# Layer 0's stencil in units of 4 channels on sixteen 32x32 tiles of TensorE

### Which function is being tuned?

```python
# x: (8, 192, 128, 128) float32
x = x + _L0_conv_ref(_gn(x), ...)     # layer 0: the change acts here
x = x + _L1_conv_ref(_gn(x), ...)     # layer 1: untouched

def _dffn(x, w_in, w_dw, fft_w, w_out):          # DIM 192, HID 510, PS 2
    h = jnp.einsum('bchw,oc->bohw', x, w_in[:, :, 0, 0])
    hp = h.reshape(B, hid, H // PS, PS, W // PS, PS).transpose(0, 1, 2, 4, 3, 5)
    fr = jnp.fft.rfft2(hp) * fft_w
    hp = jnp.fft.irfft2(fr, s=(PS, PS))
    h = hp.transpose(0, 1, 2, 4, 3, 5).reshape(B, hid, H, W)
    d = lax.conv_general_dilated(h, w_dw, window_strides=(1, 1), padding=((1, 1), (1, 1)),
                                 dimension_numbers=('NCHW', 'OIHW', 'NCHW'), feature_group_count=hid)
    x1, x2 = (d[:, :hid], d[:, hid:])            # two outputs ("sides") of 510 channels
    g = jax.nn.gelu(x1, approximate=False) * x2
    return jnp.einsum('bchw,oc->bohw', g, w_out[:, :, 0, 0])
```

### Which lines change?

A stencil unit is now 4 channels (32 partitions of `pa`, 32 columns of `mats`) where it was 8, and one `conv` call handles one side: 2 x 4 x 4 matmuls on sixteen 32x32 tiles, with column group j taking unit 4n + j and row group i writing bank i. Both sides use the same four banks in turn: side 1 waits for the gelus of side 0, and side 0 for the gates of the round before. A product, or a projection (the third cut in two), stands behind each of the eight rounds of a step. The gather of `gq` takes every fourth partition and is issued in halves; VectorE does the third residual part of a step at the start of the step after, and its store moves one step later. The number of gelu, gate and evacuation instructions is unchanged, and so are the bytes of each transfer.

```diff
-        ps_cv = [[ctx.enter_context(nc.psum_tensor(f"ps_cv{s}{i}", [P, UNIT], F32)) for i in range(2)] for s in range(2)]
+        ps_cv = [ctx.enter_context(nc.psum_tensor(f"ps_cv{i}", [P, UNIT], F32)) for i in range(4)]
...
-                    sp.wait_ge(gate_done, b * QUADS + t * 8 + (4 * c + 4 + SEED))
-                    sp.sem_inc(turn, 1)
-                    sp.wait_ge(out_done, b * OUT + (0 if static(t, 0, 1) else t * 3 - 3) + SEED)
-                    n = W if tail else UNIT
-                    for pos in range(2 if tail else 4):
-                        for j in range(2):
-                            lo = Q * j + 16 * pos
-                            sp.dma_start(gp[q][:, 2 * c + j, pos, 0:n], gq[lo:lo + 16, c, :, 0:n]).then_inc(g_in[c], 16)
+                    w = W if tail else UNIT
+                    for n in range(2):
+                        sp.wait_ge(gate_done, b * ROUNDS + t * 4 + (2 * c + n + 1 + SEED))
+                        sp.sem_inc(turn, 1)
+                        if n == 0:
+                            sp.wait_ge(out_done, b * OUT + (0 if static(t, 0, 1) else t * 3 - 3) + SEED)
+                        for pos in range(2 if tail else 4):
+                            sp.dma_start(gp[q][:, 2 * c + n, pos, 0:w], gq[pos:P:4, c, 4 * n:4 * n + 4, 0:w]).then_inc(g_in[c], 16)
...
                 def image(b, last):
                     def step(t, q):
                         more = not (last and static(t, T - 1))
-                        load_residual(b, t, q, first=static(t, 0))
                         gather_gates(b, t, q, 0)
                         if more:
                             spread_patches(b, t + 1, 0)
-                        if not static(t, 0):
-                            store(b, t - 1, 1 - q, first=static(t, 1))
+                        if not static(t, 0, 1):
+                            store(b, t - 2, q, first=static(t, 2))
+                        load_residual(b, t, q, first=static(t, 0))
                         gather_gates(b, t, q, 1)
                         if more:
                             spread_patches(b, t + 1, 1)
@@ -383,13 +384,14 @@
                             load_x(b, t + 3, 1 - q)
 
                     def tail():
-                        load_residual(b, T, 0, rows=1)
                         for c in range(2):
                             gather_gates(b, T, 0, c, tail=True)
+                        store(b, T - 2, 0)
+                        load_residual(b, T, 0, rows=1)
                         store(b, T - 1, 1)
                         store(b, T, 0, rows=1)
 
-                    loop_steps(sp, step, tail, peeled=4)
+                    loop_steps(sp, step, tail, peeled=4, head=4)
 
...
-                def conv(b, t, c, quad, tail=False):
-
-                    if quad == 0:
+                def conv(b, t, c, n, side, tail=False):
+
+                    k = 2 * side + c
+                    if n == 0 and side == 0:
                         pe.wait_ge(edge_done[c], b * (T + 1) + t + (1 + SEED))
-                    n = W if tail else UNIT
+                    if n == 0 and not tail:
+                        pe.wait_ge(pa_in[k], b * (SET * T) + t * SET + SET)
+
+                    if side:
+                        pe.wait_ge(gelu_done, b * ROUNDS + (t * 4 + 2 * c + n + 1) + SEED)
+                    else:
+                        pe.wait_ge(gate_done, b * ROUNDS + (t * 4 + 2 * c + n) + SEED)
+                    pe.sem_inc(pe_turn, 1)
+                    w = W if tail else UNIT
                     rows = range(1 if tail else 2)
-                    for side in range(2):
-                        k = 2 * side + c
-                        if quad == 0 and not tail:
-                            pe.wait_ge(pa_in[k], b * (SET * T) + t * SET + SET)
-
-                        pe.wait_ge(gate_done if side else gelu_done, b * QUADS + (t * 8 + 4 * c + quad) + SEED)
-                        pe.sem_inc(pe_turn, 1)
-                        for dr in rows:
-                            for i in range(2):
-                                for j in range(2):
-                                    u = 2 * quad + j
-                                    mm = nc.tensor.matmul(ps_cv[side][i][Q * j:Q * j + Q, 0:n], mats[Q * i:Q * i + Q, dr, 8 * k + u, :],
-                                                          pa[Q * i:Q * i + Q, k, u, dr * W:dr * W + n],
-                                                          start=(dr == 0), stop=(dr == rows[-1]), skip_group_check=True)
-                        mm.then_inc(conv_done[side], 1)
-
-                def project(b, t, q, part, tail=False):
+                    for dr in rows:
+                        for j in range(4):
+                            for i in range(4):
+                                u = 4 * n + j
+                                mm = nc.tensor.matmul(ps_cv[i][B * j:B * j + B, 0:w], mats[B * i:B * i + B, dr, 8 * k + u, :],
+                                                      pa[B * i:B * i + B, k, u, dr * W:dr * W + w],
+                                                      start=(dr == 0), stop=(dr == rows[-1]), skip_group_check=True)
+                    mm.then_inc(conv_done[side], 1)
+
+                def project(b, t, q, part, tail=False, los=range(2)):
 
 
                     if part == 0:
                         for c in range(2):
                             pe.wait_ge(g_in[c], b * GIN + t * SET + ((SET // 2 if tail else SET) + 16))
                     i = (1 if part else 0) if tail else part
-                    pe.wait_ge(added, b * OUT + (t * 3 + i - 1) + SEED)
+                    if los[0] == 0:
+                        pe.wait_ge(added, b * OUT + (t * 3 + i - 1) + SEED)
                     out = ps_out[(q + i) % 2]
...
-                    for lo in range(2):
+                    for lo in los:
...
-                    mm.then_inc(out_done, 1)
+                    if los[-1] == 1:
+                        mm.then_inc(out_done, 1)
...
-                        for quad in range(4):
-                            conv(b, t, 0, quad)
-                            if more:
-                                product(b, t + 1, 1 - q, (0, 2, 1, 3)[quad])
-                        for quad in range(4):
-                            conv(b, t, 1, quad)
-                            if quad < 3 and not static(t, 0):
-                                project(b, t - 1, 1 - q, quad)
+                        for n in range(2):
+                            for side in range(2):
+                                conv(b, t, 0, n, side)
+                                if more:
+                                    product(b, t + 1, 1 - q, (0, 2, 1, 3)[2 * n + side])
+                        for n in range(2):
+                            for side in range(2):
+                                conv(b, t, 1, n, side)
+                                if not static(t, 0):
+                                    project(b, t - 1, 1 - q, side if n == 0 else 2, los=range(side, side + 1) if n else range(2))
 
...
-                def gelu(b, t, c, quad, tail=False):
-
-                    n = W if tail else UNIT
-                    if quad == 0:
+                def gelu(b, t, c, n, tail=False):
+
+                    w = W if tail else UNIT
+                    if n == 0:
                         act.wait_ge(g_in[c], b * GIN + t * SET + 16)
-                    act.wait_ge(conv_done[0], b * QUADS + (t * 8 + 4 * c + quad + 1) + SEED)
-                    for i in range(2):
-                        ins = nc.scalar.activation(gq[:, c, 2 * quad + i, 0:n], ps_cv[0][i][:, 0:n], ACT.Gelu)
+                    act.wait_ge(conv_done[0], b * ROUNDS + (t * 4 + 2 * c + n + 1) + SEED)
+                    for i in range(4):
+                        ins = nc.scalar.activation(gq[:, c, 4 * n + i, 0:w], ps_cv[i][:, 0:w], ACT.Gelu)
                     ins.then_inc(gelu_done, 1)
...
-                        for quad in range(4):
-                            gelu(b, t, 0, quad)
-                            if quad == 3:
-                                edge(b, t + 1, 0)
-                            if more:
-                                evacuate(b, t + 1, (0, 2, 1, 3)[quad])
-                        for quad in range(4):
-                            gelu(b, t, 1, quad)
+                        for n in range(2):
+                            gelu(b, t, 0, n)
+                            for side in range(2):
+                                if n and side:
+                                    edge(b, t + 1, 0)
+                                if more:
+                                    evacuate(b, t + 1, (0, 2, 1, 3)[2 * n + side])
+                        for n in range(2):
+                            gelu(b, t, 1, n)
                         edge(b, t + 1, 1)
...
-                    last = nc.vector.tensor_tensor(mats[:, dr, :, 16 * pos:16 * pos + 16].rearrange("p k (s c) -> p k s c", s=2),
```

(112 more changed lines are left out.)

### What does the profiler show before the change?

How to read it: one execution, slowest core, us unless ns; L and a number is a source line. 1 busy time by engine, 2 the same in 40 slices (tenths; PEclk the granted TensorE clock), 3 DMA queues, 4 the chain that set the end, 5 groups by cost and what they waited for, 6 DMA issues and landing times. The chain is left out here.

```text
span 8680.7 us, 145457 instructions
## 1 busy us (share of the span) xinstructions
PE 7187.9 (83%) x52926; PEld 3884.8 (45%) x52926; DVE 2851.1 (33%) x4866; ACT 2264.3 (26%) x4814; POOL 0.2 (0%) x4
## 2 busy tenths in 40 slices
PE   0299999989989989999999998996664888865877
PEld 0155545545545545554554555553122556544222
DVE  7522222222222222222222222221006676652444
ACT  0123222322322222222222232231113334332000
POOL 0000000000000000000000000000000000000000
PEclk9999999999999999999999999997777999987888
DMA  8688878878878878878887887887972443442999
GB/s 322 201 207 214 207 181 212 215 178 211 214 180 212 212 182 208 211 187 207 213 212 180 212 215 183 215 218 187 254 212 50 108 117 78 112 104 68 343 343 338
DMA packets 1285664, 1719.57 MB, mean 198 GB/s; under 512 B 204317, under 2 KB 1128526, under 8 KB 1237070
## 3 DMA queue, kind: packets, MB, share of 16 engines
q1 hardware_dynamic: 1261774, 1589.49, 70.4%
q10 hardware_dynamic: 23552, 125.85, 4.2%
HBM read 601.99 MB, written 293.86 MB: 103 GB/s over the span
## 5 line engine op out<-in xcount | busy, mean ns | idle before, releaser
L451 PE MATMUL ps_cv<-pa,mats 64*64 64x260 f32 x33792 | 2161.9, 388 | 339.4 <-DMA pa<-ha 225.1
L451 PEld LDWEIGHTS ps_cv<-pa,mats 64*64 64x64 f32 x33792 | 1217.8, 135 | 1400.4 <-issue 1035.1
L638 DVE TENSOR_TENSOR gq<-ps_cv,gq 128x260 f32<-128x260 f32 (+1 forms) x2176 | 804.4, 411 | 3144.5 <-PE ps_cv L451 2494.3
L474 PE MATMUL ps_out<-gp,wout 128*128 128x256 f32 (+1 forms) x8448 | 1480.1, 383 | 19.6 <-DMA gp<-gq 19.6
L474 PEld LDWEIGHTS ps_out<-gp,wout 128*128 128x128 f32 (+1 forms) x8448 | 1093.3, 164 | 395.9 <-issue 165.7
L546 ACT ACTIVATE gq<-ps_cv 128x260 f32<-128x260 f32 (+1 forms) x2176 | 700.1, 378 | 1997.4 <-PE ps_cv L451 1938.5
L428 PE MATMUL ps_in<-xs,wcur 128*128 128x512 f32 x2048 | 1107.9, 664 | 51.1 <-DVE bcur L680 25.8
L523 ACT ACTIVATE ha<-ps_in,bcur 128x512 f32<-128x512 f32 x1024 | 650.2, 688 | 1882.9 <-PE ps_in L431 1517.0
L910 PE MATMUL ps_o<-oc,w 96*96 96x512 f32 x1024 | 533.8, 683 | 141.4 <-DMA oc<-cat_scratch 105.0
L652 DVE TENSOR_TENSOR xr<-ps_out,xr 128x512 f32<-128x512 f32 (+2 forms) x400 | 270.8, 677 | 1095.4 <-PE ps_out L474 1095.4
L428 PEld LDWEIGHTS ps_in<-xs,wcur 128*128 128x128 f32 x2048 | 363.4, 198 | 558.6 <-issue 507.0
(11 more groups left out here) (146 smaller groups left out, 3723.4 us busy)
## 6 DMA issues: line engine op xcount, KB each, us to landing
pa<-ha SPq DMA_DIRECT2D x2048, 130.0 KB, 3.2
gp<-gq SPq DMA_DIRECT2D x2048, 130.0 KB, 3.3
pa<-ha SPq DMA_DIRECT2D x2048, 129.5 KB, 3.1
st_x<-x SPq DMA_DIRECT2D x32, 3072.0 KB, 12.4
yin<-y_scratch SPq DMA_DIRECT2D x64, 1536.0 KB, 9.0
oy<-y_scratch SPq DMA_DIRECT2D x64, 1536.0 KB, 14.7
out<-oo ACTq DMA_DIRECT2D x64, 1536.0 KB, 14.2
xs<-x SPq DMA_DIRECT2D x128, 512.0 KB, 3.7
```

The costliest lines, as they stand in the source:

```text
L451: mm = nc.tensor.matmul(ps_cv[side][i][Q * j:Q * j + Q, 0:n], mats[Q * i:Q * i + Q, dr, 8 * k + u, :], pa[Q * i:Q * i + Q, k, u, dr * W:dr ...
L474: mm = nc.tensor.matmul(out[at, lo * n:(lo + 1) * n].rearrange("p (r qy w) -> p r qy w", qy=1 if tail else 2, w=PC), wout[:, a, P:P + Q] i ...
L638: ins = nc.vector.tensor_tensor(g, ps_cv[1][i][:, 0:n], g, ALU.mult)
```

### How long did it take before?

| | |
|---|---|
| time, median of 3 runs | 8690.29 us (8672.06 to 8691.0) |
| profiled execution: its own time, its span | 8682.79 us, 8680.7 us |
| mean granted TensorE clock | 0.927 of full speed |
| busy: PE, PE weight loads, DVE, ACT | 7187.9 (83%), 3884.8 (45%), 2851.1 (33%), 2264.3 us (26%) |
| stencil matmuls (line 451) | 33792 records, 2161.9 us busy |
| input products (lines 428 and 431) | 4096 records, 1107.9 + 600.8 us |
| projection (line 474) | 8448 records, 1480.1 us |
| gates on DVE (line 638), gelu on ACT (line 546) | 2176 each, 411 and 378 ns mean |
| evacuation of the products on ACT (line 523) | 1024, 688 ns mean |
| DMA, mean over the span | 198 GB/s, 1719.57 MB |

### Did it help?

New time over old: 1.0396, so slower.

The changed kernel takes 9024.74 us (median of 4 runs, 9017.48 to 9053.35) against 8690.65 us: ratio 1.0396, 95% interval 1.0379 to 1.0414. It is slower by 334 us where 450 us less were forecast.

What follows compares the result with a forecast made beforehand. The prediction took TensorE to bound layer 0: 5.6 us a step saved in stencil rounds, less evacuation bubbles and 1.2 us for patch waits, net 3.5 us x 128 = 450 us, giving 8240 us, range 8020 to 8560.

Steps and rivals of the forecast that it cites:

- The pace of the 32x32 records: Layer 0 stencil on TensorE: 32x32 records of 260 columns follow each other 17 ns apart, so 64 take 1.3 us.
- the last record's own length: End of each stencil round: 0.2 us added to 64 x 17 ns; 0.39 us was taken off for large tiles.
- eight rounds save: Layer 0 stencil: eight rounds a step, each 1.3 us where 2.0 us stood, save 5.6 us a step.
- a large record: Stencil of the kernel before: each 64x64 record takes 62.6 ns, 256 of them 16 us a step.
- a round comes level: Stencil round with 32x32 records: at 33 ns from record to record nothing is won.
- 8 us more a step: Layer 0 step if records come 45 ns apart: a round takes 3.1 us, the time is about 9,600 us.
- TensorE sets the pace: Layer 0: TensorE is the limit, busy 1397.8 of 1500 us, with stencil records waiting little.
- The limit from the transfers: DMA engines, busy 36 us of a step: a 39 us step is 92% full, so patch waits grow, 1.2 us.
- The strongest way to slower: Stencil: 32x32 records with weight loads only 45 ns apart, about 9,600 us; slower was given 0.11.

### Why was the prediction wrong?

**The pace of the 32x32 records: nearly right.** The prediction took 17 ns from short matmuls of 65 columns in the trace before. 64 records take 1.51 us, 17.6 ns apart. But it put the last record's own length at 0.2 us where it had taken 0.39 us off for the large tiles, and it measured 0.40. So a round costs 1.5 us, not 1.3, where it cost 2.0, and eight rounds save 3.8 us a step, not 5.6. The stencil's busy time fell from 2161.9 to 1671.4 us. Three numbers of the prediction don't come out of its rows, and none decides the outcome: a large record takes 572.2 us / 8887 = 64.4 ns, not 62.6; by its own sum a round comes level at 28 ns and not at 33; and 8 us more a step would be about 9,700 us.

**"TensorE sets the pace": the step that failed.** It was read from a busy share of 1397.8 in 1500 us and from short waits. TensorE was that full, but so was SyncE's queue, the in-order queue that issues every transfer of the layer: 57 transfers a step at about 0.6 us each, back to back, and a step of that queue was 40.6 us. Issue isn't counted as busy, and the queue's own waits were short, as what it waits for was mostly there when its turn came. With half of the stencil's columns left out of the changed kernel, every round went from 1.51 to 1.07 us, and the time was 9048.96 us against 9024.74: what TensorE saves in the stencil is worth nothing there. For the kernel before this was not tried; that its queue had no slack is shown by the two runs below, which lengthened the queue and with it the time.

**The limit from the transfers: looked for in the wrong place.** The prediction priced it by the DMA engines, "36 us of a step", busy 0.81 of the time. After the change they are busy only 0.65 at 189 GB/s for 201; what was full was the queue that feeds them.

**The strongest way to slower: wrong mechanism.** The prediction's way to a slower kernel was records 45 ns apart. The main cause of the measured outcome is the full queue, which the change made longer: from 5599 to 5993 us in layer 0. Two things lengthen it:

- The change put each store directly ahead of the residual load into the same buffer, and the load waits in the in-order queue for the store to land, 72.3 us in 1500. That order alone, given to the kernel before with its 64x64 tiles, cost 187 us (8880.28 us, ratio 1.0210). Moving the store of the changed kernel to the head of the step gave back 136 us (8888.99 us).
- Twice the stencil records make TensorE's loop body of two steps longer, and its code is then fetched again and again: 757 blocks of 16 KB for 178 (from 2000 to 2200 us, 25 and none). Next to such fetches issues on SyncE take over 1 us instead of 0.6, 410 us more in sum. The kernel before, with TensorE's body written out over four steps and nothing else, fetches 436 blocks and takes 141 us more (8821.29 us, ratio 1.0168).

That 187 + 141 = 328 us come close to the 334 us of the change is in part luck. Both were measured on the kernel before, and the changed kernel has more than twice the additional fetches (579 for 258) and of the additional time in long issues (410 us for 169). Against that stands something that neither run has: the new form of the gathers is issued in 0.60 us instead of 0.68, and the usual part of all issues fell by 199 us. With 160 us more in gaps of the queue these terms make up nearly all of the 394 us by which its layer 0 grew. How much of them is worth what in the time, each by itself, was not measured: no run has the changed kernel without the fetches, or with the old gathers.

The Trainium skill, page "Runtime: NRT & Kernel Launch", section "Instruction fetch mechanics", gives TensorE's instruction memory as 2048 instructions, and calls a crossing of a 16 KiB block "mostly hidden". The first fits the traces (some 1,400 matmul and load records in two steps before, some 2,400 after). The second does not fit the changed kernel: TensorE stands idle 241.0 us in layer 0 ahead of stencil matmuls in waits for `issue`, some 2.5 us each, many of them at or just after a turn of its loop, where it was 26.2 us, and the transfers that SyncE issues meanwhile are slowed. How a fetch slows them wasn't tried. With 9 of the 57 transfers issued by GpSimd in the kernel before, 502 SyncE issues took over 1 us and only 112 of them lie beside a fetch, so fetches aren't the only thing that lengthens an issue.

**The price of the ring behind it: left out.** By the traces even an unloaded queue wouldn't have given 450 us; this is worked out and not shown by a run. The last gates of a step, the gather of their output, the patches issued behind it, their landing, and the evacuation that may only then overwrite the buffer that the patches are read from (`ha`) form a ring. It passes TensorE only in the last four of a step's eight rounds. There the step shrank from 24.3 to 22.4 us, 1.9 us (4 x 0.48 us) and not 5.6; the rest was saved where TensorE waits anyway. With x loads, residual loads and stores issued by GpSimd the changed kernel took 8501.55 us (one run), 2.2% less than the kernel before as it stands; but with the same split the kernel before took 9625.41 us, so the split has costs of its own and the first number is no price of the tiles.

The granted clock fell from 0.96 to 0.90 (means from 1800 to 3300 us, over stretches at 2.4 and at 1.2 GHz); after a wait of 7.54 us a product took 3.78 us for 2.07. It did not set the time: at 0.87, with half of the columns left out, the time was the same.

### What carries over to other kernels?

Where one engine issues all transfers, add up its issue times over one step before pricing a faster matmul: an engine that is never counted as busy and hardly waits can be the one that is full. Here it issued 57 transfers at about 0.6 us in a step of 40.6 us. In an in-order queue don't put a load directly behind the store whose landing it needs, and when a change multiplies instructions in a loop, look at the instruction fetches and at who else slows down. And where a buffer is reused, follow the ring of waits that closes through it: a faster engine is worth only what it shortens there.

### What did the runs show of the hardware?

- Fetches of 16 KB blocks of TensorE's code come with SyncE issues of 1 to 2.5 us instead of 0.60 us (570 of 570 long issues in the changed kernel's layer 0), and a loop body of four steps instead of two, with 258 more of them, cost 141 us in a kernel that was otherwise the same.
- Once its loop body was that long, TensorE stood idle some 2.5 to 3 us at or just after a turn of the loop (241.0 us of layer 0 in waits for `issue` in the changed kernel, 26.2 us before).
- A gather of 130 KB is issued in 0.60 us (median) when it takes every fourth partition and in 0.68 us when it takes 16 neighbouring ones.
- Sixteen 32x32 tiles with f32 operands take a record and its weight load every 17.6 ns at 260 columns. At 130 columns it is (1.07 - 0.30) / 63 = 12.2 ns, so columns halved save only 30%. The last record's own length is taken off in both (0.40 and 0.30 us).
- With GpSimd issuing 9 of 57 transfers a step, SyncE's patches land in 4.6 instead of 3.2 us and its gathers take longer to issue (0.87 for 0.73 us in the mean); measured in the kernel before.
